# Expert layers: the stage that takes the next step's rows stands last in the second and third slot of the ramp

**Profile.** How to read it: one execution, slowest core, us unless ns; L and a number is a source line. 1 busy time by engine, 2 the same in 40 slices (tenths; PEclk the granted TensorE clock), 3 DMA queues, 4 the chain that set the end, 5 groups by cost and what they waited for, 6 DMA issues and landing times. The chain is left out here.

```text
span 1621.2 us, 39403 instructions
## 1 busy us (share of the span) xinstructions
PE 1401.3 (86%) x12410; PEld 945.5 (58%) x12410; DVE 1220.3 (75%) x2824; ACT 1161.0 (72%) x2631; POOL 863.7 (53%) x1140
## 2 busy tenths in 40 slices
PE   5999779999999999978981599999967708999998
PEld 2445434544544544534440599999834307999997
DVE  5777578888888888837857577777779595777775
ACT  5888537777777777757873488888757606888885
POOL 4688734544444444444434577777422107777772
PEclk9999959999999999989995799999979758999998
DMA  5022211111111111000016132222201132323332
GB/s 161 31 76 86 72 39 45 43 42 43 42 43 43 42 44 43 16 2 27 27 39 220 32 60 66 52 53 53 49 14 40 53 104 42 85 66 73 78 74 50
DMA packets 127650, 91.98 MB, mean 57 GB/s; under 512 B 18800, under 2 KB 121008, under 8 KB 127536
## 3 DMA queue, kind: packets, MB, share of 16 engines
q1 hardware_dynamic: 110128, 69.47, 15.4%
q0 software_dynamic: 17408, 20.99, 6.9%
HBM read 55.26 MB, written 35.13 MB: 56 GB/s over the span
## 5 line engine op out<-in xcount | busy, mean ns | idle before, releaser
L834 DVE TENSOR_REDUCE negmax<-s 128x2 f32<-128x1024 f32 (+3 forms) x384 | 389.4, 1044 | 56.9 <-PE s L820 49.6
L1048 ACT ACTIVATE at_p<-at_x_ps 128x512 f32<-128x512 f32 x640 | 355.2, 596 | 102.4 <-PE at_x_ps L932 95.6
L1371 POOL DMA_INDIRECT e_x_in<-xn,e_rows x256 | 269.5, 1053 | 171.9 <-issue 87.1
L1103 POOL TENSOR_SCALAR_AFFINE_SELECT at_p<-at_p 128x256 f32<-128x256 f32 (+1 forms) x448 | 190.4, 439 | 247.8 <-ACT at_p L1048 247.6
L932 PE MATMUL at_x_ps<-qr,kr 50*128 50x512 bf16 (+3 forms) x1024 | 226.3, 304 | 18.6 <-ACT at_p L1048 10.4
L1525 DVE TENSOR_TENSOR e_hid_lo<-e_hid,e_hid_hi 128x512 fp32r<-128x512 f32 x256 | 175.7, 691 | 86.4 <-ACT e_hid_hi L1478 85.1
L815 PE MATMUL s<-kr,qr 48*128 48x512 bf16 (+3 forms) x1024 | 188.3, 311 | 7.7 <-DVE negmax L834 6.0
L1477 ACT ACTIVATE e_hid<-e_h_ps 128x512 f32<-128x512 f32 x256 | 157.5, 615 | 32.1 <-PE e_h_ps L1417 31.9
L948 PE MATMUL at_o_ps<-at_p,at_va 128*32 128x512 f32 (+3 forms) x2048 | 178.9, 445 | 0.0
L1478 ACT ACTIVATE e_hid_hi<-e_h_ps 128x512 fp32r<-128x512 f32 x256 | 158.4, 619 | 0.0
L820 PE MATMUL s<-maskb,selb 64*128 64x64 bf16 x2048 | 156.4, 193 | 0.0
(11 more groups left out here) (217 smaller groups left out, 3324.0 us busy)
## 6 DMA issues: line engine op xcount, KB each, us to landing
sums<-xres SPq DMA_DIRECT2D x32, 256.0 KB
xres<-sums SPq DMA_DIRECT2D x32, 256.0 KB, 2.9
qr<-q_parts SPq DMA_DIRECT2D x128, 48.0 KB
kr<-k_parts SPq DMA_DIRECT2D x128, 48.0 KB
xres<-in_x_dram SPq DMA_DIRECT2D x8, 512.0 KB, 8.3
qr<-q_parts SPq DMA_DIRECT2D x128, 32.0 KB
xn<-m_n_xhat SPq DMA_DIRECT2D x16, 256.0 KB, 2.3
e_x_in<-xn,e_rows POOLq DMA_INDIRECT x256, 2.7
```

The lines of the kernel that those rows point to most:

```text
L834: self.nc.vector.tensor_reduce(out, scored, AX.X, ALU.max, negate=True).then_inc(self.s_read, 1)
L1048: a.activation(p_sb[g % 2][:, i, :], x_ps[i % 2][:], ACT.Exp, scale=SCALE).then_inc(x_read, 1)
L1103: sel = gp.affine_select(out=part, in_=part, compare_op=ALU.is_ge, fill=0.0, base=0, pattern=[[0, n] for n in part.shape[1:-1]] + [[1, P]] ...
L1371: nc.gpsimd.indirect_dma_start(out=x_in[k][u][:], out_offset=None, in_=xn_dram, in_offset=bass.IndirectOffsetOnAxis(ap=rows[:, at:at + 1], ...
```

**Timings so far.**

- time, median of 3 runs: 1624.12 us (1621.45 to 1624.25)
- profiled execution: 1623.63 us, span 1621.2 us
- TensorE matmul (PE): 1401.3 us busy, 86%
- VectorE (DVE): 1220.3 us, 75%
- ScalarE (ACT): 1161.0 us, 72%
- GpSimd (POOL): 863.7 us, 53%

**Reference program.**

```python
def _L1_ffn_ref(x, gate_w, w1, w2):          # n, t, d = 16, 512, 128; e = 8; f = 512
    k = int(2.0 * t / e)                     # 128 tokens for each expert
    probs = softmax(einsum('ntd,ed->nte', x, gate_w))
    g, m = top_k(probs.transpose(0, 2, 1), k)
    xin = x[batch_idx, m]                    # gather of rows
    h = gelu(einsum('nekd,edf->nekf', xin, w1))
    h = einsum('nekf,efd->nekd', h, w2)
    return zeros.at[batch_idx, m].add(g[..., None] * h)
...
x = x + 0.5 * _L1_ffn_ref(_layernorm(x), ...)   # layer e1
x = x + _L1_attn_ref(_layernorm(x), ...)        # the scan
x = x + 0.5 * _L1_ffn_ref(_layernorm(x), ...)   # layer e2
```

**Modification.**

`run` works through the list of (stage, work) pairs that each engine passes for a slot. In turn 0 (`is_first(i)`), in slots k = 1 and k = 2, the list is now sorted so that the pair of stage 0 comes last; the others keep their order. It holds for TensorE (transpose), ScalarE and VectorE (split_x), in both expert layers; GpSimd does not call `run`.

```diff
         def run(i, k, *stages):
+            if is_first(i) and k in (1, 2):
+
+                stages = sorted(stages, key=lambda x: x[0] == 0)
             for stage, work in stages:
                 at = step_at(i, k, stage)
                 if at is not None:
```

**Predicted.** TensorE, without idle time in mid-layer, was taken as the bound, so ramp delays stay: 1.9 + 1.8 = 3.7 us over the two layers, giving 1627.9 us, 8 in 10 between 1624.6 and 1630.8.

**After the run.** New time over old: 1.004, so close to no change.

| | before | changed |
|---|---|---|
| median of 18 runs | 1624.17 us (1620.22 to 1627.51) | 1630.92 us (1625.48 to 1635.44) |
| ratio | | 1.004, 95% interval 1.0029 to 1.0052 |
| profiled span | 1621.2 us | 1626.0 us |

The change makes the kernel slower by about 6.5 us (0.004 of 1624), with an interval from 4.7 to 8.4 us. The runs also spread more: 10 us between the fastest and the slowest of the changed kernel, 7 us before. In the changed kernel the time goes with the mean granted clock of the run: 1625.48 us at 0.935, 1635.44 us at 0.924.

A forecast was written before the change was run, and what follows sets the result against it.

The forecast's parts named there:

- TensorE is saturated in the middle of a layer, so a late ramp is not made up for.: Middle of an expert layer: TensorE busy 80.00 of 80 us at full clock, so a later dense stream is given back nowhere.
- up(0) starts about 1.1 us earlier and the first gelu about 1.5 us.: Second slot: up(0) goes ahead of the transpose, 1.1 us earlier; ScalarE's 1.28 us table load moves into a wait, gelu 1.5 us earlier.
- Then up(1) starts 0.8 us late and up(2) 1.9 us late.: Second and third slots: splits behind gelu and hid_lo delay up(1) to 915.9 from 915.10, up(2) to 920.3 from 918.36.
- The second layer has the same ramp, so 1.8 us.: Second expert layer: its ramp was taken to be the same as the first layer's, with 1.8 us lost.
- The pauses may also keep the clock low for some 1 to 2 us more.: Ramps: two new TensorE pauses of 1 to 2 us may keep its clock low longer, some 1 to 2 us more.
- the sum of 3.7 us: Both layers' ramps: predicted losses of 1.9 and 1.8 us together, 0.23%, just over the bound.
- The gathers are issued ahead and do not bind.: Ramps: the gathers are issued ahead and do not bind; no time was given for them.
- On the other side: only 0.8 us for each layer.: Ramps: splits fit ScalarE's and VectorE's gaps, only the second slot's 0.8 us lost per layer, about 1625.5 us; within 0.2%: 0.42.

**Why the change costs 6.5 us, and where the prediction was right and wrong.**

**The main cause.** The new order makes TensorE pause in the ramp of each expert layer, and its clock then stays at the lower level for longer, or falls back to it. In the second and third slot the split of the next rows stands behind both gelu and both subtractions for the hidden values' low half (hid_lo). TensorE waits for that split's last part, x_lo: 1.81 us before the up matmuls of step 1 (up(1)) and 0.99 us before the transposes of step 3. These waits alone put up(2), where the dense stream begins, 1.87 us later in the layer whose clock had risen by up(1).

The clock is the other part. In the same trace the work from up(1) to up(2) took 4.52 us in the layer where the clock had risen and 6.42 us in the layer where it had not. With the order as changed and the first pause filled with seven matmuls that nobody reads, the kernel took 1.0016 of the time before (1.0005 to 1.0027) instead of 1.004 (1.0029 to 1.0052): some 3.9 of 6.5 us are gone, with 1.3 to 6.5 allowed by the two intervals together. With unread matmuls ahead of each ramp to raise the clock, filling the same pause brought the changed kernel from 1.002 (1.001 to 1.003) to 0.9998 (0.9989 to 1.0007), 3.6 us, of which about 3.0 show in its two ramps behind up(0).

With the clock at its full level from up(0) to up(2), by matmuls ahead of the ramp and in the pause, the order cost 0.9 and 0.6 us in the two ramps, and about 1.6 us in time. The rest of the 6.5 us, by these figures the larger part, therefore goes with the low clock: it makes up(0) slow, which the new order no longer hides (about 1 us for each layer), and it makes up(1) and part of down(0) slow.

Point by point:

- *TensorE is saturated in the middle of a layer, so a late ramp is not made up for.* Right. It was busy for 80.00 of 80 us after the change as before, and a slot behind the ramp still takes 3.28 us.
- *up(0) starts about 1.1 us earlier and the first gelu about 1.5 us.* Right: from the layer's first gather, up(0) starts at 5.48 instead of 6.71 us and the gelu at 7.17 instead of 8.80. The gelu gains by the table load of 1.28 us, which starts right behind the split of step 0 instead of that of step 1.
- *Then up(1) starts 0.8 us late and up(2) 1.9 us late.* Right in the first layer: 0.6 and 1.87 us, through the chain that was forecast (last gelu, last hid_lo, x_lo). With the new order in the third slot alone, up(1) to up(2) of the second layer took 1.44 us longer at nearly the clock of before, by this mechanism.
- *The second layer has the same ramp, so 1.8 us.* This step failed. It lost 3.33 us in the trace. The ramp has the same instructions but not the same clock: 0.67 of full from up(1) to up(2), where the first layer had 1.00.
- *The pauses may also keep the clock low for some 1 to 2 us more.* The direction was right, but it was left out of the sum of 3.7 us, and it was too small. Beside the 3.7 us, which the first layer bears out, 2.8 us of the measured 6.5 are left for it, and filling the first pause took some 3.9 us off (1.3 to 6.5). This is the term that was mis-sized.
- *The gathers are issued ahead and do not bind.* Right: after the first two transposes no transpose waited for a gather in the changed ramps.
- *On the other side: only 0.8 us for each layer.* This did not come about in the kernel as it is. It is near what the order costs when the clock is kept up by matmuls ahead of the ramp and in the pause: 0.9 and 0.6 us in the two layers, about 1.6 us in time (with overlapping intervals).

The forecast of 1627.9 us, slower, had the direction and the chain of waits; the measured 1630.92 us lies 0.1 us above the end of its range, for want of the clock term.

Why does a low clock in up(0) matter more after the change? Before, the first gelu waited for the table load until 8.80 us after the gather, so slow matmuls in up(0) were hidden: in the first layer the kernel before started up(1) at 10.01 us after the gather with the clock raised ahead of the ramp, and at 10.03 with up(0) at the low clock. After it, the gelu waits for the matmuls: up(0) to up(1) takes 5.16 to 5.19 us with up(0) at the low level and 4.20 us at the full one. That uses up 1.0 of the 1.2 us by which up(0) starts earlier.

What stays open: the matmuls ahead of the ramp made the kernel before faster by 2.0 us (0.9978 to 0.9998 of its time), though the two ramps of its profile are together only 0.3 us shorter than those of the kernel before. That profile was taken of one of the two longest of its eleven runs, 1625.97 us against a median of 1620.42, and its first gather came at 910.60 us instead of 905.07. In the profiles of all the kernels that time lies between 903.95 and 910.60 us, with and without added matmuls, so a good part of the spread between runs arises ahead of the expert layer's ramp; what makes it was not looked into. How the 6.5 us divide between the pauses and the clock is also known only roughly, and that the pause and not chance held the clock low rests on the times of the two filled kernels: single traces show 12 to 22 slow matmuls without the pause and 12 to 31 with it.

**What to carry to other kernels.**

When TensorE's order is changed in a ramp, ask for every pause that it makes not only how long it is, but which matmuls come behind it, and what they cost at the lower clock: 24 matmuls behind a 1.8 us pause cost up to 1.9 us more here, beside 2.8 us for the two pauses, and in the profile of the changed kernel in only one of the two layers. Moving a stage behind another on all engines shortens the wait for the first input and lengthens the chain for the second; count that chain on the engines that hand over (here ScalarE and VectorE), since the gain at the front is gone as soon as the dense stream starts later: up(0) came 1.2 us earlier here and up(2) 1.9 us later. If a pause in a ramp can't be avoided, a few matmuls that nobody reads are a cheap test of how much of its cost is the clock. They must not outlast the wait: 30 of them ahead of the ramp, at the low clock, held up(0) up by 1.3 us in one layer.

**What the runs showed of the hardware that was not expected.**

- The clock fell 0.6 us after work had begun again, behind a pause of 2.28 us (and one of 0.93 us ahead of up(0)), and it stayed at the lower level for about 3.4 us (916.3 to 919.7 us, in the changed kernel with unread matmuls ahead of the ramp). With the same pause filled up to 0.65 us the clock fell in neither layer. It did not fall after the pause of 0.99 us before the transposes of step 3 in any of the traces.
- The clock of a layer's ramp differs from layer to layer in one execution: 12 slow matmuls (0.41 us and more) up to up(2) in the one and 31 in the other, with the same instructions. One profile is therefore no measure of such a cost; the 18 runs lie within 10 us.
- The table load of 1.28 us does not wait for what its activation waits for: in the changed kernel it started at 908.93 us, 2.2 us before the gelu could start. The gelu started 0.02 us behind the end of the load where it had its input (912.57 + 1.28 = 913.85, gelu at 913.87, in the kernel before). The Trainium skill ("ScalarE: Activation LUTs", section "What ACT_TABLE_LOAD costs") gives about 1.28 us for the load, which the trace bears out, and a drain of 1.38 us beside it, which does not show in these rows.
